# Ten looked-up tables instead of eight, four tiles to a lookup, and plain fp32 matmuls in two layers of a recommendation tower

### What is the reference?

```python
e = jnp.stack([tbl_0[ids[:, 0]], ..., tbl_25[ids[:, 25]]], axis=1)      # 2048 x 26 x 128
combined = jnp.concatenate([e, r_dense_x[:, None, :]], axis=1)          # 2048 x 27 x 128
interact = jnp.einsum('bfd,bgd->bfg', combined, combined)
z = interact[:, TRIU_I, TRIU_J]                                         # 351 products
h = jnp.concatenate([z, r_dense_x], axis=1)                             # 2048 x 479
h = jnp.maximum(h @ W_top1 + b_top1, 0.0)                               # 512
h = jnp.maximum(h @ W_top2 + b_top2, 0.0)                               # 256
y = h @ W_top3                                                          # 1
```

### What was edited?

- `KEPT` becomes 10: the eight tables of 8 chunks (1000 rows) and two of 10 chunks (1250 rows); 16 tables are gathered, in four groups a tile instead of five.
- A lookup is made for four tiles at once: `hot` and `ids_row` are 512 columns wide, a table fills one PSUM bank, its first 128 columns go to `feat` and the other 384 to `stage`, which holds three tiles. The ring of `hot` has four units of two chunks (before, four of four chunks of half the width).
- Layers 1 and 2 are one plain fp32 matmul for each product instead of three fp32r; the splits of weights, `zp` and `hid1` are gone.
- The order on every engine is written anew: the transposes of tile 0 come first, then the lookups of all ten tables with those of tile 1; later the lookups of a group of four tiles stand together in every fourth tile.

The core of the diff:

```diff
-KEPT = 8
-CHUNKS, VROWS = 8, 125
-UNIT = 4
-UNITS = CHUNKS // UNIT
+VROWS = 125
+CHUNKS = [8] * 8 + [10] * 2
+KEPT = len(CHUNKS)
+CHUNK_AT = [sum(CHUNKS[:n]) for n in range(KEPT + 1)]
+UNIT = 2
+UNITS = CHUNK_AT[KEPT] // UNIT
 HOTS = 4
-PAIRS = KEPT // 2
-IDS = 3
+QUAD = 4 * P
+IDS = 4
...
-            def look_up(h, p):
...
+            def look_up(q, n):
+                at = FEAT_AT["table", q, n]
                 bank_free(at)
...
+                if q == 0:
+                    pe.wait_ge(lo_ready, n + 1)
+                for i in range(CHUNKS[n] // UNIT):
+                    u = units_before(q, n) + i
+                    pe.wait_ge(hot_built, u + 1)
+                    for c in range(UNIT):
+                        ch = UNIT * i + c
+                        for part in (table_hi, table_lo):
+                            mm = nc.tensor.matmul(ps_feat[at % 2][:], part[:, CHUNK_AT[n] + ch, :],
+                                                  hot[0:VROWS, u % HOTS, c, :],
+                                                  start=(ch == 0 and part is table_hi),
+                                                  stop=(ch == CHUNKS[n] - 1 and part is table_lo))
+                    mm.then_inc(hot_free, 1)
...
                 for c in range(ZP_CHUNKS):
-                    for k, (w, x) in enumerate([(w_hi, x_hi), (w_hi, x_lo), (w_lo, x_hi)]):
-                        mm = nc.tensor.matmul(ps_mlp[at % 2][:, 0:HALF], w[:, c, n * P:(n + 1) * P], x[:, c, :],
-                                              start=(c == 0 and k == 0), stop=(c == ZP_CHUNKS - 1 and k == 2))
+                    mm = nc.tensor.matmul(ps_mlp[at % 2][:, 0:HALF], w1_sb[:, c, n * P:(n + 1) * P], zp[h % 2][:, c, :],
+                                          start=(c == 0), stop=(c == ZP_CHUNKS - 1))
...
+            for n in range(TURNS):
+                turn(0, n)
+            for n in range(KEPT):
+                look_up(0, n)
+                if n < TURNS:
+                    turn(1, n)
+            for b in range(BATCHES):
+                products(0, b)
+            for b in range(BATCHES):
+                turn(2, b)
+                products(1, b)
+            for q in range(1, TILES // 4):
+                for b in range(BATCHES):
+                    turn(4 * q - 1, b)
+                    products(4 * q - 2, b)
+                    if b == 1:
+                        layer2(2 * q - 3, 0)
+                    elif b == 2:
+                        layer2(2 * q - 3, 1)
+                layer3(2 * q - 3)
+                for n in range(5):
+                    look_up(q, n)
+                    if n < TURNS:
+                        turn(4 * q, n)
+                for b in range(BATCHES):
+                    products(4 * q - 1, b)
+                    look_up(q, 5 + b)
+                look_up(q, 9)
+                for b in range(BATCHES):
+                    turn(4 * q + 1, b)
+                    products(4 * q, b)
+                    layer1(2 * q - 2, b)
...
-                copy(feature(2 * h, GATHERED + 2 * p, GATHERED + 2 * p + 2), by_group(two[:, :, 0:P]))
...
-                copy(stage[:, 2 * p:2 * p + 2, :], two[:, :, P:HALF]).then_inc(emptied, 1)
+                copy(feature(4 * q, GATHERED + n, GATHERED + n + 1),
+                     by_group(ps_feat[at % 2][:, 0:P].rearrange("d (f s) -> d f s", f=1)))
...
+                copy(stage[:, :, n, :], ps_feat[at % 2][:, P:QUAD].rearrange("d (r s) -> d r s", r=3)).then_inc(emptied, 1)
...
+                for i in range(CHUNKS[n] // UNIT):
+                    u = units_before(q, n) + i
+                    if u >= HOTS:
+                        dve.wait_ge(hot_free, u - HOTS + 1)
+                    for c in range(UNIT):
+                        op = nc.vector.tensor_scalar(hot[0:VROWS, u % HOTS, c, :], ids_row[0:VROWS, at % IDS, :],
+                                                     row_no[0:VROWS, no + UNIT * i + c:no + UNIT * i + c + 1], None,
+                                                     ALU.is_equal)
+                    op.then_inc(hot_built, 1)
```

More of the change, by code:

```diff
@@ L20 @@
 TILES, HALVES = 16, 8
-KEPT = 8
-CHUNKS, VROWS = 8, 125
-UNIT = 4
-UNITS = CHUNKS // UNIT
+VROWS = 125
[4 more added lines that the diff above has]
+UNITS = CHUNK_AT[KEPT] // UNIT
 HOTS = 4
-PAIRS = KEPT // 2
-IDS = 3
+QUAD = 4 * P
+IDS = 4
+SIZES = sorted(set(CHUNKS))
+ROW_NO_AT = {n: sum(SIZES[:i]) for i, n in enumerate(SIZES)}
 GATHERED = TABLES - KEPT
@@ L50, in feat_turns, with units_before @@
 def feat_turns():
[L51 to L56, removed]
+    order = [("tile", 0, n) for n in range(TURNS)]
+    for n in range(KEPT):
+        order += [("table", 0, n)]
+        if n < TURNS:
+            order += [("tile", 1, n)]
+    for t in range(2, TILES):
+        if t % 4 == 0:
+            for n in range(KEPT):
+                order += [("table", t // 4, n)]
+                if n < TURNS:
+                    order += [("tile", t, n)]
         else:
             order += [("tile", t, n) for n in range(TURNS)]
-            if h + 1 < HALVES:
-                order.append(("pair", h + 1, 0))
     return {x: n for n, x in enumerate(order)}
+def units_before(q, n):
+    return UNITS * q + CHUNK_AT[n] // UNIT
 FEAT_AT = feat_turns()
@@ L104, in bass_dlrm_tower @@
         b2_sb = sb("b2_sb", [P, HID2 // P])
-        hid1_hi = sb("hid1_hi", [P, HID1 // P, HALF], F32R)
-        hid1_lo, hid1 = lo("hid1_lo", [P, HID1 // P, HALF])
+        hid1 = sb("hid1", [P, HID1 // P, HALF])
         hid2 = sb("hid2", [P, HID2 // P, HALF])
@@ L194, in _ @@
             sp.dma_start(b2_sb[:], b2).then_inc(biases_landed, 16)
[L195 to L205, removed]
+            load_dense(1)
+            for n in range(IDS):
+                load_ids_row(1, n)
+            pack(0)
+            pack(1)
+            for q in range(1, TILES // 4):
+                load_dense(2 * q)
+                for n in range(IDS, 7):
+                    load_ids_row(q, n)
+                pack(4 * q - 2)
+                for n in range(7, KEPT):
+                    load_ids_row(q, n)
+                pack(4 * q - 1)
+                load_dense(2 * q + 1)
+                for n in range(IDS):
+                    load_ids_row(q + 1, n)
+                pack(4 * q)
+                pack(4 * q + 1)
+            pack(TILES - 2)
+            pack(TILES - 1)
         @block.gpsimd
         def _(pool):
-            nc.gpsimd.iota(row_int[:], [[1, CHUNKS]], base=0, channel_multiplier=CHUNKS).then_inc(row_no_ready, 1)
+            for n in SIZES:
+                nc.gpsimd.iota(row_int[:, ROW_NO_AT[n]:ROW_NO_AT[n] + n], [[1, n]], base=0, channel_multiplier=n
+                               ).then_inc(row_no_ready, 1)
             pool.wait_ge(constants_set, 1)
@@ L265, in products @@
                 if b == 0:
-                    pe.wait_ge(emptied, FEAT_AT["tile", t, TURNS - 1] + 1)
+                    pe.wait_ge(emptied, max(FEAT_AT["tile", t, TURNS - 1], FEAT_AT["table", t // 4, KEPT - 1]) + 1)
                     pe.wait_ge(dense_put, t + 1)
-                    if t % 2 == 1:
-                        pe.wait_ge(unstaged, t // 2 + 1)
+                    if t % 4 > 0:
+                        pe.wait_ge(unstaged, t // 4 * 3 + t % 4)
                     if t < FEATS:
@@ L280, in products, with layer1 @@
                 mm.then_inc(gram_done, 1)
-            def split_matmuls(at, w_hi, w_lo, x_hi, x_lo, n):
+            def layer1(h, n):
+                if h < 0:
+                    return
+                at = OUTS * h + n
+                if n == 0:
+                    for t in (2 * h, 2 * h + 1):
+                        pe.wait_ge(packed[t % 4], PACK * (t // 4 + 1))
+                    pe.wait_ge(packed_dense[h % 2], 16 * (h // 2 + 1))
+                    if h == 0:
+                        pe.wait_ge(weights_landed, 16 * 2)
                 if at >= 2:
@@ L302, in layer2 @@
                     return
-                if n == 0:
-                    pe.wait_ge(hid1_lo_ready, HID1 // P * (h + 1))
-                split_matmuls(OUTS * h + HID1 // P + n, w2_hi, w2_lo, hid1_hi, hid1_lo, n)
+                at = OUTS * h + HID1 // P + n
+                pe.wait_ge(mlp_copied, at - 1)
+                for c in range(HID1 // P):
+                    if n == 0:
+                        pe.wait_ge(mlp_copied, OUTS * h + c + 1)
+                    mm = nc.tensor.matmul(ps_mlp[at % 2][:, 0:HALF], w2_sb[:, c, n * P:(n + 1) * P], hid1[:, c, :],
+                                          start=(c == 0), stop=(c == HID1 // P - 1))
+                mm.then_inc(mlp_done, 1)
             def layer3(h):
@@ L317, in layer3 @@
                 mm.then_inc(mlp_done, 1)
[L319 to L335, removed]
@@ L337, in odd @@
-            def odd(t):
-                h = t // 2
-                for b in range(BATCHES):
[L340 to L366, removed]
-            layer2(late + 2, 0)
-            layer2(late + 2, 1)
@@ L369, in _ @@
```

(241 more changed lines are left out.)

177 lines of the change are left out of this document (35 added, 142 removed).

### What did one profiled run look like?

One profiled execution on the slowest core, in us unless ns is written; L12 is line 12 of the kernel. 1 busy time (PEld: TensorE's weight loads), 2 busy tenths in 40 slices (PEclk: granted clock), 3 DMA queues, 4 the chain that ended last, 5 costly groups with the idle time before them and its releaser, 6 DMA issues.

```text
span 448.5 us, 7868 instructions
## 1 busy us (share of the span) xinstructions
PE 374.7 (84%) x2944; PEld 361.9 (81%) x2944; DVE 253.6 (57%) x718; ACT 197.2 (44%) x379; POOL 283.1 (63%) x294
## 2 busy tenths in 40 slices
PE   0356337699779998999999997999999989998876
PEld 0355336699779997998999897989998989898765
DVE  4465064597755676567495744946784569323211
ACT  1133405344533464345644562456445644565423
POOL 6763516777777777777777777777777777720000
PEclk9996658699988999899999996999999999999989
DMA  4548440323265227322662255215732261211000
GB/s 122 166 154 213 158 82 24 100 76 73 73 103 138 54 68 148 93 53 62 90 157 54 62 80 165 54 49 85 147 81 51 80 154 52 53 42 30 7 12 2
DMA packets 30053, 38.86 MB, mean 87 GB/s; under 512 B 7248, under 2 KB 24280, under 8 KB 29888
## 3 DMA queue, kind: packets, MB, share of 16 engines
q1 hardware_dynamic: 20784, 19.46, 20.5%
q0 software_dynamic: 9216, 18.89, 15.6%
q10 hardware_dynamic: 16, 0.01, 0.0%
HBM read 35.18 MB, written 0.01 MB: 78 GB/s over the span
## 4 chain that ended last, share of the span: by engine, by line
PE 41%; POOL 19%; DMA 15%; SPq 12%; issue 8%; DVE 3%; ACT 2%; ACTq 0%
POOL rows L219 19%; PE ps_feat L255 14%; PE ps_gram L278 14%; DMA rows<-in_tbl,ids_now 12%; PE ps_mlp L287 8%; SPq L160 6%; PE ps_feat L237 3%; DVE hot L555 2%; DMA ids_row<-in_ids_kept 2%; SPq L192 2%; SPq L180 1%; PE ps_mlp L315 1%; SPq L166 1%; SPq L194 1%; ACT feat L396 1%
## 5 line engine op out<-in xcount | busy, mean ns | idle before, releaser
L219 POOL DMA_INDIRECT rows<-in_tbl,ids_now x288 | 282.5, 981 | 111.8 <-issue 84.3
L555 DVE TENSOR_SCALAR hot<-ids_row,row_no 125x256 fp32r<-125x256 int32 x512 | 159.0, 385 | 23.5 <-DMA ids_row<-in_ids_kept 18.6
L255 PE MATMUL ps_feat<-hot,table_hi 125*128 125x256 f32 x512 | 135.9, 302 | 40.2 <-DVE table_lo L541 35.6
L278 PE MATMUL ps_gram<-feat 128*128 128x108 f32 x1024 | 133.8, 287 | 13.8 <-ACT feat L396 8.3
L278 PEld LDWEIGHTS ps_gram<-feat 128*128 128x128 f32 x1024 | 128.3, 203 | 16.4 <-ACT feat L396 10.4
L255 PEld LDWEIGHTS ps_feat<-hot,table_hi 125*128 125x128 f32 x512 | 104.1, 203 | 41.9 <-issue 34.5
L255 PE MATMUL ps_feat<-hot,table_lo 125*128 125x256 f32 x512 | 132.2, 295 | 0.0
L255 PEld LDWEIGHTS ps_feat<-hot,table_lo 125*128 125x128 f32 x512 | 104.0, 203 | 0.0
L380 DVE COPY z<-ps_gram 32x208 f32<-32x208 f32 x128 | 46.9, 366 | 98.1 <-PE ps_gram L278 94.0
L396 ACT COPY feat<-ps_feat 128x512 f32<-128x512 f32 (+1 forms) x80 | 76.0, 974 | 12.5 <-PE ps_feat L237 8.2
L380 ACT COPY z<-ps_gram 32x208 f32<-32x208 f32 x128 | 41.7, 326 | 62.0 <-PE ps_gram L278 59.1
(11 more groups left out here) (31 smaller groups left out, 199.1 us busy)
## 6 DMA issues: line engine op xcount, KB each, us to landing
ids_row<-in_ids_kept SPq DMA_DIRECT2D x32, 256.0 KB, 8.7
rows<-in_tbl,ids_now POOLq DMA_INDIRECT x288
table_lo_before<-in_tbl SPq DMA_DIRECT2D x8, 500.0 KB
dense<-in_dense_t SPq DMA_DIRECT2D x8, 128.0 KB
w_lo_before<-in_w SPq DMA_DIRECT2D x1, 1024.0 KB, 9.5
zp_lo_before<-in_dense_t SPq DMA_DIRECT2D x8, 128.0 KB
zp_lo_before<-z SPq DMA_DIRECT2D x16, 39.0 KB
zp_lo_before<-z SPq DMA_DIRECT2D x16, 36.0 KB
```

What stands on the lines that cost most here:

```text
L219: nc.gpsimd.indirect_dma_start(rows[:, f, :], None, gathered[f], bass.IndirectOffsetOnAxis(ap=ids_now[:, t, f:f + 1], axis=0),).then_inc(r ...
L255: mm = nc.tensor.matmul(ps_feat[at % 2][:, k * HALF:(k + 1) * HALF], part[:, n, ch, :], hot[0:VROWS, u % HOTS, c, :], start=(ch == 0 and p ...
L278: mm = nc.tensor.matmul(ps_gram[at % 2][:, c, 0:4 * F], four, four.rearrange("d (j f) -> d j f", f=FPAD)[:, :, 0:F], start=True, stop=True)
L555: op = nc.vector.tensor_scalar(hot[0:VROWS, u % HOTS, c, :], ids_row[0:VROWS, at % IDS, n % 2, :], row_no[0:VROWS, ch:ch + 1], None, ALU.i ...
```

### What were the times without the change?

| what | value |
|---|---|
| time, median of 3 | 450.39 us |
| profiled execution, its own time | 450.29 us |
| its span | 448.5 us |
| mean granted TensorE clock | 0.935 |
| PE / weight load busy | 374.7 / 361.9 us (84% / 81%) |
| DVE / ACT / POOL busy | 253.6 / 197.2 / 283.1 us |
| lookups, 1024 matmuls of 256 columns, mean each | 302 and 295 ns |
| products, 1024 records | 133.8 us busy |
| gathers on POOL | 288, 282.5 us busy |
| chain that ended last | PE 41%, POOL 19%, DMA 15%, SP queue 12% |

### Faster or slower?

New time over old: 1.0222, so slower.

The changed kernel takes 460.7 us (median; 458.64 to 464.79) where the kernel before takes 450.62 us in the same session: ratio 1.0222, 95% interval 1.0182 to 1.0262. It is 10 us slower. Its profiled execution spans 458.4 us at a mean granted clock of 0.989, against 448.5 us at 0.935.

The account below looks back on a forecast made before the run. The prediction took TensorE to bound the kernel once the tables are in. In us: 450 + 29 (lookups) - 4 (transposes) + 16 (layers) - 25 (work hidden in the head) - 2 (head's end) + 6 (waits) = 470, range 450 to 488.

Parts of the forecast that it names:

- Once the tables are in, the kernel is bound by TensorE: Behind the table loading, TensorE was taken to set the pace: busy 48.66 of 50 us at full clock.
- Lookups: TensorE's table lookups: 672 matmuls of 512 columns at 0.225 us, 151 us against about 122, or 29 us more.
- Layers: Layers 1 and 2 on TensorE: a plain matmul about 0.45 us against 0.38 for three split ones, about 16 us more.
- The head: Start up to the first products: lookups of four tiles hide there, about 25 us saved; its end moves from 82 to 80 us.
- Waits for one-hots: Later lookup stages: a build (0.58 us) is slower than its two matmuls (0.45), about 6 us of waits in all.

### Why it came out slower, and which terms held

The forecast was slower, 470 us in 450 to 488; the measured 460.7 us is 2% under its middle. The direction stood on the right ground, TensorE's added work, but one premise was incomplete, and the terms for the head, the layers and the waits were off, in directions that cancel.

**The main cause is the two tables more.** They are 20 chunks x 2 parts x 4 = 160 further matmuls of 512 columns, 36.4 us of TensorE at 0.2275 us, for 32 gathers and 32 transposes less. With eight tables kept and everything else of the change in place the kernel took 442.7 us, 2.1% faster than before; with ten it takes 2.2% more than before. Of the 15.7 us between the two spans 12.4 lie behind the head (354.5 against 366.9 us) and 3.3 in it. Plain layers alone gave 1.2% (ratio 0.988, 0.985 to 0.991), and from there to the four-tile lookups with eight tables the ratio falls to 0.979 (0.971 to 0.986), a step that the two intervals don't quite separate.

**The second cause is the longer head.** Against the kernel before, the changed one lost 15.5 us in the head, ahead of the first products, and won 5.6 us behind it. With ten tables and only the head's order changed (tables loaded one place earlier, and split first) it took 453.2 us, ratio 1.004. So either cause taken away undoes the loss; only without the two tables is there a gain. Both at once was not run.

**"Once the tables are in, the kernel is bound by TensorE" is the step that failed.** The kernel before was held by GpSimd as well. Its windows said so: GpSimd had 38.1 us busy in each 50 us, and gathers of 0.94 us with 0.30 us between two can't have more. With two gathers a tile left out and every matmul kept, it took 436.2 us against 453.1, 17 us less, and the stretch behind the head 17.6 us less: 9.3 us of it was TensorE's idle time, 8.3 us its busy time, which shrank with the clock. The forecast's sum knew only costs behind the head and left this gain out. The pace of the gathers is not all of it, though. The kernel with eight tables and the new lookups has the 288 gathers of the kernel before and the same 38 of 50 us of GpSimd, and still takes 354.5 us behind the head instead of 372.5. Its last gather starts 9 us later than before (403.8 against 394.8 us), and what follows takes 38.9 us instead of 53.7, with TensorE busy for 35.7 us instead of 44.5 and idle for 3 instead of 9. Which part of the change shortened that end was not taken apart. Likewise the plain layers, put in alone, cost nothing for more than one reason: the clock rose, waits for splits fell, and waits for gathers took their place.

**Lookups: held.** Forecast 151 us for all, 29 more. Measured 672 x 0.2275 = 153 us, against 1024 x 0.119 = 122: 31 more. Twice the width costs 1.91 times the step; that is all that the wider lookups give on TensorE.

**Layers: the size was off.** Forecast 16 us more; its own steps, 192 x (0.45 - 0.38), give only 13. The blocks of four say 48 x (1.74 - 1.51) = 11 us: the guess of 0.45 us came from a pair of layer 3 matmuls with a switch in it, and a plain one takes 0.435. The Trainium skill, page "FP8 and Floating Point Precision", section "TensorE Precision Notes", has true fp32 as four passes through the array. The trace agrees roughly, 0.435 us being 3.7 steps of 0.119 us, where the split form pays three.

**The head: a miss of 17 us.** The forecast had its end move from 82 to 80 us. By ScalarE's first copy of products it ended at 76.0 us before (the 82 us of the forecast was VectorE's copy of the same products, which came later because VectorE was building one-hots) and at 91.5 us after, 15.5 us later. The lookups of four tiles did hide in it, as forecast: TensorE is busy 52.4 us in it, before 31.9. But it became a longer chain. The tables to load are 10 instead of 8 and the id rows 2.5 MB instead of 1 MB; from the fifth table on each load stands behind a wait for one-hots, where before no table's load did; ScalarE waits for the load before it empties a bank, and VectorE puts a split between two builds. Loading the tables one place earlier and splitting first took 9.0 us off the head and 8.8 us off the span. The split order alone gave nothing beyond the measurement's interval, so the wait in front of the loads is what counts, at least together with it. With eight tables, and the order of loads as in the changed kernel, the head still ended at 88.2 us, so the two tables are the smaller part. What is left with the better order, 82.5 against 76.0 us before, stays open.

**Waits for one-hots: 6 us forecast, none found.** The forecast took 0.58 us for a build. It takes 0.44, and against 0.455 us for its two matmuls that is just fast enough: behind the head no wait of TensorE ends with a one-hot.

**The sum was near by luck.** In the forecast's own terms, the head was 17 us too short, some 18 us of gain behind it were left out, and layers and waits were 5 and 6 us too dear, lookups 2 us too cheap: 470 + 17 - 18 - 5 - 6 + 2 = 460. It was near the 460.7 us because these cancel, not because each was known. The 18 us are an estimate here: they are what leaving out gathers won in the kernel before, and no run shows how much of it the changed kernel won in that way.

### What carries over to other kernels?

An engine whose busy time never exceeds a fixed share, here 38 of 50 us in stretch after stretch, may be saturated: add the gap between two of its instructions before you call it idle. When two engines pace a kernel together, work moved from one to the other pays only down to the point where they meet; here 30 gathers less were worth 17 us in the kernel before, and the 160 matmuls that stood in for 32 of them are 36 us of TensorE. And loads that need no wait should be queued ahead of a load that waits for a buffer; here that was worth 9 us.

### What did the runs show of the hardware?

- An fp32r matmul of 125 x 128 by 256 columns steps at 0.119 us, and one of 512 columns at 0.2275 us, at a granted clock of 2.4 GHz. In stretches at 1.2 GHz they step at 0.213 and 0.427 us. TensorE's timeline of the changed kernel has one such stretch in the head:

```profile
61.51 0.47 PE L268 MATMUL ps_feat<-hot,table_hi 125*128 125x512 f32 x1 [2.21 <-issue]
61.82 0.40 PE L268 MATMUL ps_feat<-hot,table_lo 125*128 125x512 f32 x1
...
67.61 0.77 PE L268 MATMUL ps_feat<-hot,table_hi 125*128 125x512 f32 x1 [2.18 <-issue]
68.17 0.63 PE L268 MATMUL ps_feat<-hot,table_lo 125*128 125x512 f32 x1
68.60 0.63 PE L268 MATMUL ps_feat<-hot,table_hi 125*128 125x512 f32 x1
```

Ahead of the slow ones, at 67.6 us, TensorE had stood for 2.2 us; pauses of the same length before 61.5 and before 75.2 us were not followed by a lower clock.
- The clock before was at 0.81 on average up to 76 us and 0.96 behind; with fewer gathers and the same matmuls it was 0.98 behind. So less waiting went with a higher clock there: TensorE's busy time for the same 2778 records fell from 342.8 to 334.5 us.
- Comparing 512 ids to a row number costs VectorE 0.44 us and 256 ids 0.31 us: doubling the columns adds only 0.13 us, 0.5 ns a column, where the forecast had doubled most of it.
- A gather of 128 rows keeps GpSimd busy for 0.94 us in the median of 288 (the longest 2.5 us), with 0.30 us between two, and does so in unbroken series of 18 and more gathers, which take in every gathered table, from 1250 to 125,000 rows. The Trainium skill, page "DMA: Bandwidth & Descriptors", section "Latency and other measured facts", puts the first byte of a DMA issued from GpSimd at about 1 us, for the emission overhead of its cores. No trace here has that first byte by itself; the 0.94 us for which GpSimd is busy with a gather are of that size.
